# Three up chunks of a dense layer at the end of the attention before it, and another order of the opening

**Trace summary.** How to read it: one execution, slowest core, us unless ns; L and a number is a source line. 1 busy time by engine, 2 the same in 40 slices (tenths; PEclk the granted TensorE clock), 3 DMA queues, 4 the chain that set the end, 5 groups by cost and what they waited for, 6 DMA issues and landing times.

```text
span 3006.7 us, 45440 instructions
## 1 busy us (share of the span) xinstructions
PE 2911.0 (97%) x16020; PEld 2343.8 (78%) x16020; DVE 1355.0 (45%) x3644; ACT 1310.9 (44%) x3273; POOL 883.1 (29%) x743
## 2 busy tenths in 40 slices
PE   6899999997999999999899999999999999999999
PEld 4677777774788888888677777788888888888887
DVE  6777777774422222222366666543333332222222
ACT  4787777775433333233266666532222232111111
POOL 3788888884011101111155555300000000000000
PEclk8999999998999999999999999999999999999999
DMA  3011111013311101111201221331111141211111
GB/s 144 26 50 50 51 50 49 31 54 139 119 50 50 40 10 50 49 50 39 88 27 63 67 67 49 120 109 56 56 57 56 67 147 53 70 42 43 43 42 43
DMA packets 90816, 185.39 MB, mean 62 GB/s; under 512 B 10272, under 2 KB 12960, under 8 KB 88160
## 3 DMA queue, kind: packets, MB, share of 16 engines
q1 hardware_dynamic: 86272, 176.08, 17.0%
q10 hardware_dynamic: 4320, 6.41, 0.7%
HBM read 131.01 MB, written 51.45 MB: 61 GB/s over the span
## 4 chain that ended last, share of the span: by engine, by line
PE 49%; DVE 1%; issue 0%; POOL 0%; ACT 0%; DVEq 0%
PE kept L97 10%; PE kept L99 10%; PE kept L98 10%; PE m_psD L99 4%; PE m_psD L97 4%; PE m_psD L98 4%; PE a_psS L2173 2%; PE kept L2194 2%; PE kept L2183 1%; PE a_psF L2183 1%; PE kept L2162 1%; PE a_psF L2194 0%; PE kept L2675 0%; PE kept L323 0%; DVE a_nmax L2323 0%
## 5 line engine op out<-in xcount | busy, mean ns | idle before, releaser
L97 PE MATMUL kept<-m_hh,m_up_high 128*128 128x512 f32 x1024 | 404.2, 395 | 14.5 <-PEq L54 6.6
L99 PE MATMUL kept<-m_hh,m_up_low 128*128 128x512 f32 x1024 | 399.8, 390 | 0.0
L98 PE MATMUL kept<-m_hl,m_up_high 128*128 128x512 f32 x1024 | 399.6, 390 | 0.0
L99 PE MATMUL m_psD<-m_down_high,m_ul 128*128 128x512 f32 x1024 | 398.5, 389 | 0.0
L97 PE MATMUL m_psD<-m_down_high,m_uh 128*128 128x512 f32 x1024 | 398.4, 389 | 0.0
L98 PE MATMUL m_psD<-m_down_low,m_uh 128*128 128x512 f32 x1024 | 398.3, 389 | 0.0
L2769 DVE TENSOR_TENSOR m_u<-kept,m_gate 128x512 f32<-128x512 f32 x128 | 88.5, 692 | 603.2 <-PE kept L99 603.2
L1672 ACT ACTIVATE m_act<-kept,m_b 128x512 f32<-128x512 f32 x128 | 88.1, 688 | 448.7 <-PE kept L99 448.7
L665 POOL TENSOR_TENSOR a_prob<-a_prob,a_rd 128x512 f32<-128x512 f32 x208 | 233.1, 1139 | 108.8 <-DVE a_rd L1288 107.8
L770 ACT ACTIVATE a_prob<-a_prob,a_nmax 128x256 f32<-128x256 f32 x512 | 253.2, 498 | 26.8 <-DVE a_nmax L1278 26.8
L1773 DVE TENSOR_TENSOR m_ul<-m_act,m_uh 128x512 fp32r<-128x512 f32 x128 | 100.8, 790 | 360.3 <-ACT m_uh L1675 360.3
(11 more groups left out here) (218 smaller groups left out, 5834.1 us busy)
## 6 DMA issues: line engine op xcount, KB each, us to landing
a_xin<-x SPq DMA_DIRECT2D x34, 512.0 KB, 4.7
a_xres<-x SPq DMA_DIRECT2D x64, 256.0 KB, 4.4
x<-a_y SPq DMA_DIRECT2D x64, 256.0 KB, 2.0
x<-m_y SPq DMA_DIRECT2D x64, 256.0 KB, 2.0
m_xres<-x SPq DMA_DIRECT2D x62, 256.0 KB, 5.3
m_xin<-x SPq DMA_DIRECT2D x60, 256.0 KB, 5.1
hidden<-m_h SPq DMA_DIRECT2D x8, 1024.0 KB, 5.0
x3h<-m_y SPq DMA_DIRECT2D x32, 256.0 KB, 2.2
```

What stands on the lines that cost most here:

```text
L97: eng.matmul(out, stat[0], mov[0], start=first, stop=False)
L98: eng.matmul(out, stat[0], mov[1], start=False, stop=False)
L99: return eng.matmul(out, stat[1], mov[0], start=False, stop=last)
```

**Timings so far.**

- median of 3 runs: 3014.1 us (3010.54 to 3016.83)
- profiled execution's own time: 3008.62 us
- its span: 3006.7 us
- PE busy: 2911.0 us, 97%
- PEld busy: 2343.8 us, 78%
- DVE / ACT / POOL busy: 1355.0 / 1310.9 / 883.1 us

**Task.**

```python
def _L0_cond_ref(x, cond_BD, attn_bias, Wqkv, q_bias, v_bias, scale_mul_log, Wproj, bproj, Wada, bada, Wfc1, bfc1, Wfc2, bfc2):
    ada = (jax.nn.silu(cond_BD) @ Wada.T + bada).reshape(Bs, 1, 6, Cx)
    gamma1, gamma2, scale1, scale2, shift1, shift2 = [ada[:, :, i, :] for i in range(6)]
    def attn(xin):
        qkv = (xin @ Wqkv.T + qkv_bias).reshape(Bs, Lx, 3, H, D)      # H = 16, D = 32
        ...
        qn = q / jnp.maximum(jnp.linalg.norm(q, axis=-1, keepdims=True), 1e-12) * sm
        kn = k / jnp.maximum(jnp.linalg.norm(k, axis=-1, keepdims=True), 1e-12)
        p = jax.nn.softmax(jnp.einsum('bhqd,bhkd->bhqk', qn, kn) + attn_bias, axis=-1)
        ...
        return o @ Wproj.T + bproj
    x = x + attn(_ln(x) * (scale1 + 1.0) + shift1) * gamma1
    h = _gelu_tanh((_ln(x) * (scale2 + 1.0) + shift2) @ Wfc1.T + bfc1)   # 2048 wide
    x = x + (h @ Wfc2.T + bfc2) * gamma2
    return x
```

**Modification.** Up chunks 0, 1 and 2 of the dense layer's first block are computed at the end of the attention's program block, into kept2, kept3 and kept0; kept0 is a bank that the dense layer uses for transposes. The dense block then starts its TensorE work with up chunk 3, the gelus of the first three come one in each of the steps 0, 1 and 2, and its weight pieces are split in later steps. In the opening ScalarE rounds the first two weight pieces ahead of the first modulation, the scale's fold stands ahead of the shift's product, GpSimd takes the second sequence's layer-norm powers ahead of the first norm power, and VectorE's `angles()` comes much later.

```diff
--- before.py
+++ after.py
@@ -191,6 +191,7 @@
         self.stats_ready, self.mean_ready, self.var_ready, self.rstd_ready, self.xn_ready = [
             sem(n) for n in ("stats", "mean", "var", "rstd", "xn")]
         self.hT_ready, self.h32_ready, self.hh_ready, self.hl_ready = sem("hT"), sem("h32"), sem("hh"), sem("hl")
+        self.up_ready = sem("up")
         order = [("up", 0, 1), ("up", 1, 2), ("up", 2, 4), ("down", 0, 1), ("down", 1, 2), ("up", 4, 6), ("down", 2, 4), ("up", 6, 8),
                  ("down", 4, 6), ("up", 8, 11), ("down", 6, 8), ("up", 11, 14), ("down", 8, 11), ("up", 14, 16), ("down", 11, 14),
                  ("down", 14, 16)]
@@ -232,6 +233,16 @@
         for t in range(self.TT):
             last = pe.transpose(ps[:, t * P:(t + 1) * P], self.xn[:, t, c * P:(c + 1) * P], ident[:, :])
         last.then_inc(self.hT_ready, 1)
+
+    def hidden(self, pe, ps, b, j):
+        parts = self.up.parts("p (j k n) -> p j k n", j=self.NJ, k=CC)
+        if b.first():
+            self.weights.wait_for(pe, "up", j)
+        for k in range(CC):
+            if j == 0:
+                pe.wait_ge(self.hl_ready, b.count(CC, k + 1))
+            last = split_products(pe, ps[:, :], [w[:, j, k, :] for w in parts], (self.hh[:, k, :], self.hl[:, k, :]), k == 0, k == CC - 1)
+        last.then_inc(self.up_ready, 1)
 
     def modulate(self, act, ps, b, c):
         act.wait_ge(self.hT_ready, b.count(CC, c + 1))
@@ -714,9 +725,9 @@
                     first, second = At(0, 0), At(0, 1)
                     layer_norm(first, 0)
                     layer_norm(first, 1)
-                    norms(first, 0)
                     layer_norm(second, 0)
                     layer_norm(second, 1)
+                    norms(first, 0)
                     norms(first, 1)
                     make_unit(first, 1)
                     even(first, 0)
@@ -796,19 +807,18 @@
 
                 def opening():
                     first, second = At(0, 0), At(0, 1)
+                    for n in range(2):
+                        weights.round(act, n)
                     for pair in range(2):
                         modulate(first, pair)
-                        weights.round(act, pair)
-                    weights.round(act, 2)
-                    weights.round(act, 3)
+                    for n in range(2, 6):
+                        weights.round(act, n)
                     act.wait_ge(const_ready, 2)
                     act.activation(sm[:, 0:H0], sm[:, 0:H0], ACT.Exp).then_inc(const_ready, 1)
                     take_k(first, 0)
                     squares(first, 0)
-                    weights.round(act, 4)
                     take_k(first, 1)
                     squares(first, 1)
-                    weights.round(act, 5)
                     modulate(second, 0)
                     modulate(second, 1)
                     weights.round(act, 6)
@@ -1116,11 +1126,11 @@
                 def opening():
                     first, second = At(0, 0), At(0, 1)
                     section_product(0)
+                    pe.wait_ge(early_loaded, 64)
+                    section_fold(0)
                     section_product(1)
-                    pe.wait_ge(early_loaded, 64)
                     transposes_h(first, 0)
                     transposes_h(first, 1)
-                    section_fold(0)
                     section_fold(1)
                     project_q(first, 0)
                     project_k(first, 0)
@@ -1140,6 +1150,11 @@
 
                 opening()
                 over_batches(body, first=0)
+                pe.wait_ge(y_bias, B * TB)
+                pe.wait_ge(pT_ready[15 % G], B * NG)
+                pe.wait_ge(oTl_ready, B * NG)
+                for j, bank in enumerate((2, 3, 0)):
+                    dense.hidden(pe, psF[bank], At(0, 0), j)
 
             @block.vector
             def _(dve):
@@ -1316,25 +1331,25 @@
                     for t in range(TB):
                         layer_norm(first, t)
                         normalise(first, t)
-                    take_rows(1)
-                    angles()
                     dve.wait_ge(early_loaded, 64)
                     by_feature(0)
+                    take_rows(1)
+                    for n in range(2):
+                        weights.rest(dve, n)
                     by_feature(1)
                     for pair in range(2):
                         low_h(first, pair)
-                        weights.rest(dve, pair)
                     weights.rest(dve, 2)
                     weights.rest(dve, 3)
                     limit_scales()
                     take_q(first, 0)
+                    layer_norm(second, 0)
+                    weights.rest(dve, 4)
+                    layer_norm(second, 1)
+                    weights.rest(dve, 5)
                     square_sums(first, 0)
                     take_q(first, 1)
-                    weights.rest(dve, 4)
-                    layer_norm(second, 0)
-                    layer_norm(second, 1)
                     square_sums(first, 1)
-                    weights.rest(dve, 5)
                     normalise(second, 0)
                     normalise(second, 1)
                     take_v(first, 0)
@@ -1344,6 +1359,7 @@
                     take_v(first, 1)
                     low_h(second, 0)
                     inverses(first, 1)
+                    angles()
                     low_h(second, 1)
                     weights.rest(dve, 6)
                     take_rows(2)
@@ -1512,10 +1528,9 @@
         weights = dense.weights
         tiles = weights.tiles
         tiles["down"] = SplitTile(nc, ctx, "m0_down", NJ, C)
-        W1 = tiles["up"].parts("p (j k n) -> p j k n", j=NJ, k=CC)
         W2 = tiles["down"].parts("p (j n) -> p j n", j=NJ)
 
-        hh, hl, b1 = dense.hh, dense.hl, dense.small["b1"]
+        b1 = dense.small["b1"]
         xres = sb("xres", [P, 2, C])
         gamma = sb("gamma", [P, 2, C])
         b2 = sb("b2", [P, C])
@@ -1533,7 +1548,8 @@
         stored = [sem(f"stored{i}") for i in range(TT)]
         gamma_loaded = sem("gamma_loaded")
         hT_ready, hl_ready = dense.hT_ready, dense.hl_ready
-        up_ready, act_ready, uh_ready, ul_ready, down_ready = sem("up"), sem("act"), sem("uh"), sem("ul"), sem("down")
+        up_ready = dense.up_ready
+        act_ready, uh_ready, ul_ready, down_ready = sem("act"), sem("uh"), sem("ul"), sem("down")
         y_bias, y_gamma, y_ready = sem("y_bias"), sem("y_gamma"), sem("y_ready")
 
 
@@ -1542,7 +1558,8 @@
         TAKEN = 4
         NEXT_AT = {6: 0, 7: 1, 8: 2, 9: 3}
         EARLY = 3
-        PIECES_AT = {0: (3, 4, 5), 1: (6, 7), 2: (8, 9), 3: (10, 11), 4: (12, 13), 5: (14, 15)}
+        HIDDEN, GELU_AT = 3, {0: 0, 1: 1, 2: 2, 3: None}
+        PIECES_AT = {1: (3, 4), 2: (5,), 3: (6, 7), 4: (8, 9), 5: (10, 11), 6: (12, 13), 7: (14, 15)}
 
         STATS_AT, ROOT_AT, NORM_AT = {4: 0, 5: 1, 6: 2, 7: 3}, {8: 0}, {8: 0, 9: 1, 10: 2, 11: 3}
         HT_AT = {12: 0, 13: 1, 14: 2, 15: 3}
@@ -1550,6 +1567,9 @@
 
         def chunk(b, s, lag):
             return (b, s - lag) if s >= lag else (b - 1, NJ + s - lag)
+
+        def gelu_chunk(b, s):
+            return (b, GELU_AT[s]) if b.first() and s in GELU_AT else chunk(b, s, ACT_LAG)
 
         def pieces(b, s, fn, table):
             if s in table and b.live(NB):
@@ -1669,7 +1689,8 @@
                 def gelu(b, j):
                     act.wait_ge(up_ready, b.count(NJ, j + 1))
                     wait(act, ul_ready, b.count(NJ, j - 1))
-                    act.activation(act32[:, j % 2, :], psU[j % 2][:, :], ACT.Gelu_apprx_tanh, bias=b1[:, j:j + 1]).then_inc(act_ready, 1)
+                    ps = psT[0] if b.first() and j == HIDDEN - 1 else psU[j % 2]
+                    act.activation(act32[:, j % 2, :], ps[:, :], ACT.Gelu_apprx_tanh, bias=b1[:, j:j + 1]).then_inc(act_ready, 1)
                     act.wait_ge(act_ready, b.count(NJ, j + 1))
                     wait(act, down_ready, b.count(NJ, j - 3))
                     act.activation(uh[:, j % 4, :], act32[:, j % 2, :], ACT.Copy).then_inc(uh_ready, 1)
@@ -1682,8 +1703,8 @@
 
                 def body(b):
                     for s in range(NJ):
-                        bb, j = chunk(b, s, ACT_LAG)
-                        if bb.live(NB):
+                        bb, j = gelu_chunk(b, s)
+                        if bb.live(NB) and j is not None:
                             gelu(bb, j)
                         if b.first():
                             for n in PIECES_AT.get(s, ()):
@@ -1704,18 +1725,12 @@
             def _(pe):
                 def transposes_h(b, c):
                     pe.wait_ge(consts_loaded, 32)
+                    pe.wait_ge(act_ready, HIDDEN)
                     dense.transposes(pe, psT[c % 2], ident, b, c)
 
                 def up(b, j):
-                    if b.first():
-                        weights.wait_for(pe, "up", j)
```

(9 more changed lines are left out.)

**Effect.** Run time stayed within half a per cent, down by 0.44%.

The kernel with the change took 3000.73 us (median of 6 runs, 2998.25 to 3004.72), the kernel before 3014.11 us (6 runs, 3010.54 to 3017.26). The ratio is 0.9956, with a 95% interval from 0.9944 to 0.9968: 13.3 us less, between 9.6 and 16.9. Forecast were 3003 us and a range of 2996 to 3009.

A forecast was written before the change was run, and what follows sets the result against it. The prediction took TensorE to bound the kernel, busy for 97% of the span. About 5 us from the opening and 6.4 us from the passage, together 11.4 us off 3014.1, gave 3003 us, range 2996 to 3009.

The forecast's parts named there:

- TensorE bounds the kernel and waits in both places, so that an earlier start is kept: Whole kernel: TensorE busy 97% of the span but waiting at both changed places; an earlier start there moves everything behind it.
- The opening's sum of 5 us: Opening: the heads' transposes, at 52.39 after 4.83 us idle, start about 5 us earlier through a shorter wait for GpSimd's product.
- an earlier start of GpSimd's first norm power: Opening, GpSimd's chain: the first norm power starts perhaps 0.5 us earlier.
- two small powers taken out from between the norm powers: Opening, GpSimd: the second row block's small powers come ahead of the first norm power, taking about 2.2 us out of the chain.
- a wait for VectorE's inverse that goes: Opening: GpSimd's product waits 2.83 us for VectorE's inverse; afterwards the inverse comes nearly at once, 2.5 us more.
- earlier projections: Opening: TensorE's projections, with the angles out of VectorE's way, bring the next block's transposes forward, so the inverse comes sooner.
- The angles fit into later work: After the opening: the moved angles, under 3 us of VectorE, should fit into TensorE's later work.
- The passage's sum of 6.4 us: End of the first attention into the dense layer: fourth up chunk 7 us earlier, less about 0.6 us for the clock.
- three chunks moved into idle time: End of the first attention: three up chunks of 12 matmuls run from 741.5 to 749.7, where TensorE idled 6.62 us.
- TensorE's second climb: Passage: the clock climbs a second time, a matmul taking 0.76 us against 0.39, which costs about 0.6 us.
- full clock for the early chunks: End of the first attention: the three early chunks' matmuls run some 0.23 us apart at full clock.
- The start forecast for it, 754.7: Dense block: after the block change near 751, ScalarE's table load and two gelus take about 3.7 us, then the fourth chunk starts.

**Why the prediction was right in its number, and which of its steps were not.**

**The main cause.** The time fell by 13.3 us (9.6 to 16.9) because two stretches in which TensorE waited for other engines became shorter, and both gains are kept to the end. With the opening's new order alone the kernel took 0.34% less (0.18 to 0.51%), 10 us; with the passage's changes alone 0.22% less (0.12 to 0.32%), 7 us; the sum, 0.56%, agrees with the whole within the intervals. In the traces the heads' transposes start at 46.5 to 47.3 us in the four kernels with the whole new opening, where they started at 52.39 and 51.60 with the old one: about 5 us, 2.0 of which hang on VectorE's angles, moved out of the way of the first weights. From the last fold's end to the fifth up chunk 22.81 us pass instead of 26.56: 3.8 us, since ScalarE now comes to the first gelus before it waits for weights (3.15 us before).

**TensorE bounds the kernel and waits in both places, so that an earlier start is kept: right.** With the opening changed alone, the last fold, some 690 us later, ended 7.5 us earlier, and the transposes had started 5.2 us earlier. The other 2.3 us are not the edit's for certain. The stretch between the two took from 684.3 to 689.2 us in eight executions, one of each kernel, whatever the opening.

**The opening's sum of 5 us: right in its total, wrong in its parts.** The forecast added an earlier start of GpSimd's first norm power, two small powers taken out from between the norm powers, and a wait for VectorE's inverse that goes. The trace of the change splits the 5.13 us so: the first norm power starts 1.57 us earlier (forecast 0.5); from its start to the second's end it takes 11.05 us instead of 12.83, 1.8 us less (forecast 2.2); the product of the units waits 0.50 us and not 2.83, 2.3 us less (forecast 2.5); and that product itself takes 3.03 us instead of 2.50 (not forecast). That GpSimd's order takes 2.2 us out of the chain was the step that failed: with only that order put back, the transposes started at 47.38 instead of 47.26, and the chain took 11.90 us against 11.05. The small powers took 1.24 us there against 2.16 before; VectorE stood idle from 36.95 to 38.05 there, where before it had split a weight piece. What carried the opening more than I had said was VectorE's angles. They had stood ahead of the first split of the weights; with them alone put back, the first projection started at 23.32 instead of 20.59 and the transposes at 49.27, 2.0 us later, and the kernel was 9.3 us under before instead of 13.3 (the intervals overlap).

The wait for the inverse went as forecast, but not for the reason given, earlier projections. With the angles put back the first projection started 0.34 us later than before, and still the product waited only 0.50 us and the heads' transposes started 3.12 us earlier. Before, VectorE made the inverse behind the low part of the next sequence's input, which waits for TensorE's transposes of it; these started at 46.52, behind a value projection that had waited 2.17 us for the low part of a weight piece and then ran eight matmuls of 0.57 to 0.63 us. So this was the path that ended last, and GpSimd's chain, whose second norm power ended at 46.92, had 2.8 us to spare. In the six kernels with the new opening the wait is gone, and the transposes start at 43.40 with the angles at the old place and at 39.8 to 40.9 in the others. That the earlier rounding (ScalarE) and splitting (VectorE) of the projections' last two weight pieces took it away is how the rows read; no run put that order alone back.

**The angles fit into later work: right, at a price.** They now run beside GpSimd's product, and both get slower: the angles' multiplication 2.08 us instead of 1.23, the product 3.03 instead of 2.50; with the angles back at the old place they took 1.23 and 2.50 again. In the trace of the change VectorE has:

```profile
44.12 2.08 DVE L1204 TENSOR_TENSOR a_ang<-a_posf,a_freq 128x1024 f32<-128x1024 f32 x1
```

The Trainium skill, "SBUF — State Buffer", section "Who interferes with whom", says that a VectorE instruction with two SBUF inputs contends with a GpSimd instruction that reads SBUF. The multiplication and the product are such a pair, and the trace agrees.

**The passage's sum of 6.4 us: right in sign, 2.6 us too large, and for a wrong reason.** The forecast saw three chunks moved into idle time as the gain; the fifth chunk's start shows 3.75 us of it. With the chunks computed in the dense block again and everything else of the change kept, the fifth chunk started 21.68 us after the fold's end, not later than the change's 22.81, and the kernel was 0.40% faster than before (0.25 to 0.55%) against 0.44%, both with the new opening. What helps is that the first gelus now come ahead of the splitting of three weight pieces, on ScalarE and on VectorE. In the old order ScalarE waited 3.15 us for a piece's load before it came to the first gelu, and TensorE's third chunk waited 3.17 us for that gelu. Nor is the transposes' bank needed for it: in the version with the chunks in the block, `up` still waits for the first gelu before the third chunk, by its own semaphore, and TensorE did not idle there. The moved chunks only bring an idle time of 4.67 us behind them, while ScalarE loads its table and computes two gelus, in place of the 6.62 us ahead of them.

**The mis-sized term is the clock.** Forecast were 0.6 us for TensorE's second climb, and full clock for the early chunks. After the 4.67 us of idle time all twelve matmuls of the fourth chunk ran at the lower of the two levels, 1.2 GHz (granted clock 0.50): 5.28 us instead of the 2.72 of a chunk at full clock, a loss of 2.6 us. The first early chunk, with its first six matmuls at that level, took 4.10 us and lost another 1.4. Together that is 3.9 us where 0.6 was forecast. The loss differs between executions: in the four traces with the early chunks and nothing in the idle time the fourth chunk took 4.44 to 5.29 us. With eight more matmuls in that idle time it took 2.85 us, and from the end of the early chunks to the fifth chunk 11.05 us passed instead of 11.86 to 12.89. With the climb out of the way the split of the next weight piece became the limit: it held TensorE for 0.8 us.

The forecast also misread a row, which made the miss look smaller. It took 761.84 for the start of the fourth chunk before; that is the third chunk's tenth matmul, and the fourth started at 762.52. The start forecast for it, 754.7, would have been 7.8 us earlier and not 7. Counted from the last fold's end it started after 14.70 us instead of 21.12, 6.4 us earlier, and its own slow run used up 2.6 of them.

**That 3003 was near although the passage was overrated is in part luck.** The opening's and the passage's stretches together give 5.1 + 3.8 = 8.9 us; the timed runs give 13.3, at least 9.6. What fills the gap, and so brings the time close to the forecast, is not shown as an effect of any one edit. The profiled execution of before was 5.5 us faster than its median, and its stretch behind the fifth chunk, 2238.7 us, was the shortest of eight traces (2242.3 to 2247.9 in the other seven). Among those seven is the kernel with only the opening changed, whose code behind that point is that of before. Whether the kernel before usually spends longer there than the changed one, or in the attention, would need several traces of the same kernel and stays open.

**What to carry to other kernels.**

When a block begins with work that another engine must finish (a table load, two gelus), put that chain ahead of the engine's work that waits for loads; here the kernel was 0.40% faster than before without the move of 8 us of TensorE's work into the block before, and 0.44% with it, the new opening being in both. Before counting TensorE's work moved into an idle stretch as gain, ask what it waits for afterwards: the wait moves behind it, and the clock may fall there. Preparatory work that nobody needs yet (the angles) cost 2.7 us at the first projection on the engine that splits the first weights, and half a microsecond where it was put instead. And before a chain is shortened, look whether its result waits for another: here GpSimd's had 2.8 us to spare, and the path that ended last began with TensorE's wait for a weight piece.

**What the runs showed of the hardware that was not expected.**

- How many matmuls run at the lower clock differs in one and the same code. In the change's trace the first early chunk ran six at half clock and then rose; the fourth chunk, after 4.67 us of idle time, ran all twelve at half clock. In the kernel with eight more matmuls in that idle time, whose code up to there is the change's, the first early chunk ran at full clock from its start (0.47 us for its first matmul against 0.77). The Trainium skill, "TensorE: Matmul & The Clock Gate", section "What's actually happening", says that the number of cold matmuls at a start differs from run to run in one and the same kernel; the traces agree.
- ScalarE's table load took 1.28 us, and the gelu started 0.02 us after it (744.96 + 1.28 = 746.24, gelu at 746.26). The Trainium skill, "ScalarE: Activation LUTs", section "What ACT_TABLE_LOAD costs", gives about 1283 ns for the load, which agrees, and about 1380 ns of drain for each switch, which these rows do not show. Nor does the load before the change, in the middle of ScalarE's work: it began 0.01 us after the activation ahead of it (755.11 + 1.06 = 756.17, load at 756.18), and the gelu followed 0.01 us after it (757.47).
- The stretch of the attention between two points, behind the opening, took from 684.3 to 689.2 us in one execution each of eight kernels that have the same code there. A single pair of traces is therefore good for the cause of a wait of 1 us, and bad for a total of 5 us.
